# FFN tiles of a decoder layer finished at other points of the last conv slots and of the next stage

**Trace summary.** One profiled execution on the slowest core, in us unless ns is written; L12 is line 12 of the kernel. 1 busy time (PEld: TensorE's weight loads), 2 busy tenths in 40 slices (PEclk: granted clock), 3 DMA queues, 4 the chain that ended last, 5 costly groups with the idle time before them and its releaser, 6 DMA issues. The chain is left out here.

```text
span 2156.9 us, 39825 instructions
## 1 busy us (share of the span) xinstructions
PE 2084.8 (97%) x11264; PEld 1174.6 (54%) x11264; DVE 1663.5 (77%) x1729; ACT 1313.6 (61%) x2429; POOL 492.8 (23%) x972
## 2 busy tenths in 40 slices
PE   9999999999999999999999999999999899988996
PEld 4788775444444444444444444444444477756773
DVE  4333356888999999999989999998998367885786
ACT  0112113778888888888888888888887533443344
POOL 0000000121212212121221212122121452564244
PEclk9999998999999999999999999999999999998997
DMA  4456645456475565665665564655657567744672
GB/s 161 137 156 157 179 127 98 80 117 135 101 135 130 101 139 112 112 138 97 132 137 101 126 136 101 135 128 103 138 110 207 166 251 302 281 172 137 234 259 79
DMA packets 205965, 315.24 MB, mean 146 GB/s; under 512 B 105168, under 2 KB 105168, under 8 KB 193616
## 3 DMA queue, kind: packets, MB, share of 16 engines
q1 hardware_dynamic: 205904, 314.47, 57.9%
HBM read 211.06 MB, written 101.19 MB: 145 GB/s over the span
## 5 line engine op out<-in xcount | busy, mean ns | idle before, releaser
L233 DVE TENSOR_REDUCE neg_max<-psum 128x1 f32<-128x1024 f32 x1024 | 1205.9, 1219 | 139.8 <-PE psum L226 139.7
L612 ACT ACTIVATE probs<-psum 128x512 f32<-128x512 f32 x2048 | 1065.3, 606 | 281.3 <-PE psum L539 277.0
L539 PE MATMUL psum<-q_op,k_op 50*128 50x512 f32 x2048 | 753.7, 452 | 8.1 <-POOLq L683 3.3
L539 PEld LDWEIGHTS psum<-q_op,k_op 50*128 50x128 f32 x2048 | 354.8, 192 | 586.5 <-ACT probs L612 566.3
L226 PE MATMUL psum<-k_op,q_op 48*128 48x512 f32 x2048 | 623.0, 480 | 0.8 <-DVE neg_max L233 0.8
L548 PE MATMUL psum<-probs,v_op 128*32 128x512 f32 x4096 | 549.8, 609 | 5.7 <-ACT probs L612 2.9
L226 PEld LDWEIGHTS psum<-k_op,q_op 48*128 48x128 f32 x2048 | 390.5, 315 | 20.7 <-issue 4.4
L191 PE MATMUL psum<-x_wino,conv_w 128*128 128x512 f32 x1152 | 275.2, 395 | 0.7 <-DMA conv_w<-conv_w_parts_dram 0.7
L191 PEld LDWEIGHTS psum<-x_wino,conv_w 128*128 128x128 f32 x1152 | 214.6, 188 | 46.7 <-issue 1.1
L244 POOL CAST neg_max_parts<-neg_max 128x8 fp32r<-128x8 f32 x128 | 24.5, 191 | 918.8 <-DVE neg_max L233 918.8
L548 PEld LDWEIGHTS psum<-probs,v_op 128*32 128x32 f32 x4096 | 82.6, 108 | 137.3 <-ACT probs L612 69.3
(11 more groups left out here) (104 smaller groups left out, 1665.5 us busy)
## 6 DMA issues: line engine op xcount, KB each, us to landing
q_op<-qk_parts_dram SPq DMA_DIRECT2D x384, 128.0 KB, 4.1
conv_w<-conv_w_parts_dram SPq DMA_DIRECT2D x32, 1536.0 KB, 6.7
qk_parts_dram<-qk_parts SPq DMA_DIRECT2D x128, 256.0 KB, 3.2
k_op<-qk_parts_dram SPq DMA_DIRECT2D x384, 64.0 KB, 4.1
conv_w_parts_dram<-conv_w_parts SPq DMA_DIRECT2D x16, 1536.0 KB, 6.1
attended_dram<-out SPq DMA_DIRECT2D x64, 256.0 KB, 2.2
attended_parts_dram<-o_parts SPq DMA_DIRECT2D x128, 128.0 KB, 2.3
gates<-in_ctx_dram SPq DMA_DIRECT2D x32, 512.0 KB, 7.6
```

The costliest lines, as they stand in the source:

```text
L233: nc.vector.tensor_reduce(ops["max"][b][:, t:t + 1], mem["pair"][t % 2][:], AX_X, ALU.max, negate=True).then_inc(ops["maxed"], 1)
L539: nc.tensor.matmul(score_bank(i, n, j, last), kop[i][r, j // 2, n // 2 * P:(n // 2 + 1) * P], qop[i][r, j // 2, j % 2 * HALF:(j % 2 + 1) * ...
L612: nc.scalar.activation(probs[n % DEEP][:, j, :], score_bank(k, n, j, last), ACT.Exp, scale=SCALE).then_inc(exp_done, 1)
```

**Old kernel.**

| | before |
|---|---|
| time, median of 3 runs | 2157.04 us (2153.88 to 2160.73) |
| the profiled execution | 2158.94 us, span 2156.9 us |
| mean granted clock of TensorE | 0.978 |
| TensorE busy | 2084.8 us, 97% |
| VectorE busy | 1663.5 us, 77% |
| ScalarE busy | 1313.6 us, 61% |
| GpSimd busy | 492.8 us, 23% |
| busy, 1900 to 1980 us (PE / DVE) | 62.7 / 64.7 us of 80 |
| busy, 2120 to 2157 us (PE / DVE) | 16.4 / 25.5 us of 37 |

**Task.**

```python
x = _layernorm(x + attention(x))                      # 32 heads of 16, then the product with wo
# gated convolution: 2 taps, 512 -> 4 * 512 channels
out = uss + conv + bias[None, :, None]
it, ot, gt, ft = jnp.split(out, 4, axis=1)
it, ot, gt, ft = (sigmoid(it), sigmoid(ot), jnp.tanh(gt), sigmoid(ft))
ct = ft * z0c + it * gt
ht = ot * jnp.tanh(ct)
x = _layernorm(x + jnp.concatenate([ht, ct], axis=1))
# FFN
x_int = jnp.clip(jnp.round(x / scale), -127, 127)
w = ternary_weight.astype(jnp.float32) - 1.0
x = _layernorm(x + jnp.einsum('bsi,oi->bso', x_int * scale, w) + bias)
```

**Patch.** The FFN work of each pair is put at other places in all engines' programs. Slots 12 to 15 no longer take tiles s - 6 and s - 4 ahead of their gates; behind the gates of slot 12 tile 7 is taken out and 9 and 10 are rounded, behind those of slot 13 tile 8 is taken out, 11 rounded and 9 taken out, behind those of slot 14 tile 10 is taken out (while ScalarE computes the gate), and behind those of slot 15 tile 12 is rounded. TensorE gets products 8 and 9 and turns 9 and 10 in slot 14, product 10 and turn 11 in slot 15. One tile fewer is left over for `wo_stage(1)` and for the end, where the tiles stand earlier or in another order. The DMA queue's program is unchanged. The diff, without GpSimd's part and the removed `ffn_part` helpers:

```diff
@@ -808,11 +808,14 @@
     WO_TILES = ((0, 0), (0, 1), (1, 0), (1, 1), (0, 2), (1, 2), (0, 3), (1, 3)) + \
         tuple((bi, t) for bi in range(2) for t in range(KC, TT))
     ORDER = (tuple(range(TILES)), (0, 1, 2, 3, 4, 5, 8, 9, 6, 10, 11, 7, 12, 13, 14, 15))
-    O_AT = ({}, {0: 10, 1: 11, 3: 12, 4: 13, 6: 14, 8: 15})
-    R_AT = ({}, {0: 12, 1: 13, 2: 14, 3: 15})
-    TURN_AT = ({}, {4: 12, 5: 13, 7: 14, 8: 15})
-    FFN_AT = ({}, {1: 10, 2: 11, 5: 12, 6: 13, 8: 14, 10: 15})
-    COPY_AT = ({}, {1: 12, 2: 13, 4: 14, 5: 15})
+    O_AT = ({}, {0: 11, 1: 12, 3: 13, 4: 14, 6: 15})
+    R_AT = ({}, {0: 13, 1: 14, 2: 15})
+    TURN_AT = ({}, {2: 12, 4: 13, 6: 14, 7: 15})
+    FFN_AT = ({}, {0: 11, 3: 12, 5: 13, 7: 14, 8: 15})
+    COPY_AT = ({}, {1: 13, 3: 14, 4: 15})
+    O_SLOT = {s: s - 6 for s in range(6, CONVS - 3)}
+    R_SLOT = {s: s - 4 for s in range(4, CONVS - 3)}
+    GAP_O, GAP_R, GAP_LAST = {12: 7, 13: 8, 14: 10}, {12: (9, 10), 13: (11,), 15: (12,)}, {13: 9}
     X_AT = {2: 10, 3: 11, 4: 9, 6: 12, 7: 14, 8: 13, 10: 15}
 
     def wo_tile(pos):
@@ -837,12 +840,17 @@
             if i in O_AT[p]:
                 takes("ffn", p - 1, O_AT[p][i])
             takes("wo", p, pos)
-        for s in range(CONVS + (6 if p else 0)):
-            if s >= 6:
-                takes("ffn", p, s - 6)
-            if s < CONVS and s % 4 >= 2:
+        for s in range(CONVS):
+            if s in O_SLOT:
+                takes("ffn", p, O_SLOT[s])
+            for slots in (GAP_O, GAP_LAST):
+                if s in slots:
+                    takes("ffn", p, slots[s])
+            if s % 4 >= 2:
                 for bi in range(2):
                     takes("ch"[s % 4 - 2], p, s // 4, bi)
+    for q in range(11, TILES):
+        takes("ffn", 1, q)
 
     added = {(0, pos): pos for pos in range(TILES)}
     for q in tuple(range(9)) + tuple(X_AT.values()):
...
@@ -1207,16 +1218,32 @@
                 def convs(p):
                     for s in range(CONVS):
                         m, g = s // 4, s % 4
-                        if s >= 4:
-                            integers(p, s - 4)
+                        if s in R_SLOT:
+                            integers(p, R_SLOT[s])
                         act.wait_ge(gate_in, p * CONVS + s + 1)
                         col = GATES[g] * KC + m
                         A.activation(gin[:, g, :, :], gin[:, g, :, :], ACT.Tanh if g == 1 else ACT.Sigmoid,
                                      bias=cb[:, col:col + 1]).then_inc(gate_out, 1)
-                        if s >= 4:
-                            copy_turned(p, s - 4)
-                        if s >= 6:
-                            apply_ffn(p, s - 6)
+                        if s in R_SLOT:
+                            copy_turned(p, R_SLOT[s])
+                        if s in O_SLOT:
+                            apply_ffn(p, O_SLOT[s])
+                        if s == 12:
+                            integers(p, 9)
+                            apply_ffn(p, 7)
+                            integers(p, 10)
+                        if s == 13:
+                            copy_turned(p, 9)
+                            integers(p, 11)
+                            apply_ffn(p, 8)
+                            copy_turned(p, 10)
+                            apply_ffn(p, 9)
+                        if s == 14:
+                            copy_turned(p, 11)
+                            apply_ffn(p, 10)
+                        if s == 15:
+                            integers(p, 12)
+                            copy_turned(p, 12)
                         if g == 2:
                             act.wait_ge(cell_made, p * KC + m + 1)
                             A.activation(gin[:, 1, :, :], gin[:, 0, :, :], ACT.Tanh).then_inc(tanh_made, 1)
@@ -1230,8 +1257,17 @@
                 convs(0)
                 wo_stage(1)
                 convs(1)
-                for s in range(CONVS, CONVS + 6):
-                    ffn_part(1, s)
+                apply_ffn(1, 11)
+                integers(1, 13)
+                copy_turned(1, 13)
+                apply_ffn(1, 12)
+                integers(1, 14)
+                copy_turned(1, 14)
+                integers(1, 15)
+                apply_ffn(1, 13)
+                copy_turned(1, 15)
+                apply_ffn(1, 14)
+                apply_ffn(1, 15)
 
             @block.tensor
             def _(pe):
@@ -1298,11 +1334,15 @@
                         pe.wait_ge(cw_in[n % 2], (n // 2 + 1) * DMA)
                         for c in range(KC):
                             if c == 1 and s >= 6:
-                                ffn(p, s - 6)
-                            if c == KC - 1 and s >= 5:
+                                ffn(p, 10 if s == 15 else s - 6)
+                            if c == 2 and s >= 14:
+                                turn(p, 9 if s == 14 else 11)
+                            if c == KC - 1 and s == 14:
+                                ffn(p, 9)
+                                turn(p, 10)
+                            if c == KC - 1 and 5 <= s < 14:
                                 turn(p, s - 5)
                             conv_block(p, s, c)
-                    turn(p, CONVS - 5)
 
                 pe.wait_ge(late["wo_made"], 1)
                 wo_stage(0)
@@ -1311,10 +1351,10 @@
                 convs(0)
                 wo_stage(1)
                 convs(1)
-                for q in range(CONVS - 6, TILES):
+                ffn(1, 11)
+                for q in range(12, TILES):
+                    turn(1, q)
                     ffn(1, q)
-                    if CONVS - 4 <= q + 1 < TILES:
-                        turn(1, q + 1)
 
             @block.vector
             def _(dve):
...
@@ -1421,7 +1455,10 @@
                 def convs(p):
                     for s in range(CONVS):
                         m, g = s // 4, s % 4
-                        ffn_part(p, s)
+                        if s in O_SLOT:
+                            out_of_ffn(p, O_SLOT[s])
+                        if s in R_SLOT:
+                            rounded(p, R_SLOT[s])
                         both = gin[:, g, :, :].rearrange("p b (i e) -> p b i e", e=2)
                         dve.wait_ge(conv_full, p * CONVS + s + 1)
                         dve.wait_ge(c_in[g], (p * KC + m + 1) * DMA)
@@ -1430,6 +1467,13 @@
                             both, ALU.add))
                         V.tensor_tensor(both, mem["pair"][s % 2][:].rearrange("p (e b i) -> p b i e", e=2, b=2), both,
                                         ALU.add).then_inc(gate_in, 1)
+                        if s in GAP_O:
+                            out_of_ffn(p, GAP_O[s])
+                        if s in GAP_R:
+                            for q in GAP_R[s]:
+                                rounded(p, q)
+                        if s in GAP_LAST:
+                            out_of_ffn(p, GAP_LAST[s])
                         if g == 2:
                             dve.wait_ge(gate_out, p * CONVS + s + 1)
                             V.tensor_tensor(gin[:, 0, :, :], gin[:, 0, :, :], gin[:, 1, :, :], ALU.mult)
@@ -1454,8 +1498,14 @@
                 convs(0)
                 wo_stage(1)
                 convs(1)
-                for s in range(CONVS, CONVS + 6):
-                    ffn_part(1, s)
+                out_of_ffn(1, 11)
+                rounded(1, 13)
+                out_of_ffn(1, 12)
+                rounded(1, 14)
+                out_of_ffn(1, 13)
+                rounded(1, 15)
+                out_of_ffn(1, 14)
+                out_of_ffn(1, 15)
 
 
 _INS = ["x", "x_t", "wq", "wk", "wv", "vq_t", "vk_t", "vv_t", "wq_b", "wk_b", "wv_b", "vq_b", "vk_b", "vv_b",
```

More of the change, by code:

```diff
@@ L1081, in add_ffb @@
                     G.tensor_tensor(x_at(bi, t), x_at(bi, t), ffb[:], ALU.add).then_inc(x2b_made, 1)
-                def ffn_part(p, s):
-                    if s >= 6:
-                        inv_std("ffn", p, s - 6)
-                    if 0 <= s - 4 < TILES:
-                        add_ffb(p, s - 4)
                 def pad(p):
@@ L1120, in convs @@
                     for s in range(CONVS):
-                        ffn_part(p, s)
+                        if s in O_SLOT:
+                            inv_std("ffn", p, O_SLOT[s])
+                        if s in R_SLOT:
+                            add_ffb(p, R_SLOT[s])
+                        if s in GAP_O:
+                            inv_std("ffn", p, GAP_O[s])
+                        if s in GAP_R:
+                            for q in GAP_R[s]:
+                                add_ffb(p, q)
+                        if s in GAP_LAST:
+                            inv_std("ffn", p, GAP_LAST[s])
                         if s % 4 >= 2:
@@ L1141, in _ @@
                 convs(1)
-                for s in range(CONVS, CONVS + 6):
-                    ffn_part(1, s)
+                inv_std("ffn", 1, 11)
+                add_ffb(1, 13)
+                inv_std("ffn", 1, 12)
```

(5 more changed lines are left out.)

**After the run.** Change in run time: -0.4%.

The changed kernel takes 2148.57 us (median of 5 runs, 2145.02 to 2156.60) beside 2157.04 us (5 runs) before. The ratio is 0.996 with a 95% interval of 0.9942 to 0.9977: 8.5 us faster.

The account below looks back on a forecast made before the run. TensorE bounds each pair up to conv slot 14, then VectorE's in-order queue. Saving 3.5 us per pair (7 us) plus 2.5 us between pairs, 9.5 us in all, gives 2147.5 us, between 2140 and 2156.

Parts of the forecast that it names:

- The slots: Conv slots 14 and 15, each pair: 2.5 us off VectorE's chain, 0.5 us of tile 10 showing, 1.4 us more on TensorE.
- The passage between the pairs: Output projection of pair 1: about half of a 4.3 us wait for a load goes, 2.5 us; tail work 2.85 us less.
- The end: Tail of pair 1: finishing tile 10 and rounding 12 move into gaps behind the gates, 2.85 us less.
- case for a slower kernel: TensorE stalls some 4 us per pair, tail loses its gain as ScalarE normalises tile 11 first; about 2161 us, chance 0.07.
- the sum of 9.5 us: Whole kernel: 3.5 us for each pair, 7 us for two, plus 2.5 us from the load between the pairs.

**Why the prediction was right in its sum and wrong in two of its parts.**

The change makes the kernel 0.4% faster (2148.57 against 2157.04 us; forecast 2147.5). The main cause of the measured gain is that TensorE waits less in the passage from pair 0 to pair 1, because FFN tiles were finished earlier there: a load of attention operands for pair 1 goes out 6.2 us sooner (worth 3.3 to 4.2 us), and the work in its new order is itself further on (2.6 to 3.5 us). From the gates of slot 0 of pair 0 to those of slot 0 of pair 1 the kernel takes 8.6 us less, of 9.05 in all in the traces. With the new order in pair 0 alone and pair 1 as before, it has all of the gain (384.31 us from slot 0 of pair 0 to the end, beside 384.74 with the full change and 393.79 before).

**The slots: right, within 0.4 us.** Forecast: slot 14 is reached 1.4 us later, because TensorE has one more product and one more transposition ahead of it, and from there to slot 15 VectorE saves 2.0 us, as the finishing of tile 9 and the rounding of tile 11 leave (2.5 us) and finishing tile 10 hides all but 0.5 us in the wait for ScalarE's gate. Measured: +1.39 and -2.26 us in pair 0, +1.20 and -1.62 in pair 1. In pair 1 finishing tile 10 shows with 0.9 us and not 0.5, since VectorE waits 0.50 us for its product first. The larger saving in pair 0 is no gain of the order: there the first half of the rounding of tile 11 took 1.10 us before, beside 0.47 in pair 1.

**The passage between the pairs: right in direction, too small.** Forecast were 2.85 us less for a tile fewer, and about half of a 4.3 us wait for a load, 2.5 us, because VectorE seemed nearly as full as TensorE; together 5.35 us. From slot 15 to slot 0 of pair 1 it measured 7.77 us. The term that was too small is the load's: 3.3 to 4.2 us, and 1.0 us of clock behind it that the sum did not have. The chain of waits of the kernel before shows what held that load (start us, us, what):

```profile
1933.65 0.63 POOL rstd L1064
1934.35 0.20 POOL neg_mean_rstd L1066
1934.63 0.83 ACT out L1154
1935.47 0.34 SPq L954
1935.86 0.43 SPq L935
1936.34 0.45 SPq L782
1936.83 8.00 DMA o_lo<-attended_parts_dram
1944.87 5.50 PE psum L191 x12
```

GpSimd's statistics and ScalarE's normalising of tile 12 released its store, the store stood ahead of the load in the DMA queue, the load took 8 us, and TensorE stood still for the last 4.3 of them. The new order takes tile 12 out 13.7 instead of 23.0 us after the gates of slot 15, and the load goes out 25.2 instead of 31.4 us after them; what holds it there now is the entry ahead of it in the queue, which waits until tile 13 is taken out, from 23.6 us on. The kernel before with only the load moved ahead of that store had TensorE past its last wait 3.3 us earlier, and the changed kernel with only the load held back (behind the store of tile 13, so that it goes out at 31.0 us) had it 4.2 us later; the order of the other work is worth 2.6 us with the load late and 3.5 us with it early, among other things because tile 11 is turned inside slot 15 and TensorE no longer waits 5.1 us for its integers: its first product of the output projection starts 1.4 us before the gates of slot 15 instead of 1.1 us behind them. Both parts together are 6.8 us. The last 1.0 us is the clock: the same three output tiles and conv slot took 19.2 us before at a granted clock of 0.70 in their first 10 us, and 18.2 us after at 0.83; in the kernel before with only the load moved, and in the changed kernel with only the load held back, 16.6 us at 1.00. The mean of 0.70 or 0.83 is a mix of the levels 1.2 and 2.4 GHz behind a wait: in the kernel before the products behind the wait for the load start 0.43 us apart, and later 0.23 us at full clock. The Trainium skill (TensorE: Matmul & The Clock Gate, What's actually happening) says that the clock has just these two levels and follows how busy the engine has been; the trace agrees, the clock being low in this passage only in waits and for some microseconds behind them.

**The end: wrong.** Forecast: with tile 10 and rounding 12 out of the tail, 2.85 us less there. Measured: 30.76 us from slot 15 to the end beside 30.75. This is the step that failed, and the runs show where the 2.85 us went. ScalarE works in the order of its program, and the new program has it normalise tile 11 before it makes the integers of tile 13, and tile 12 before those of 14. The prediction named this in its case for a slower kernel, but its sum has no term for it. With the integers of tiles 13 and 14 put ahead of the normalising of tiles 11 and 12, and nothing else changed, the stretch took 28.69 us: 2.07 us less. From the finishing of the first tile of the tail to the end of the kernel it was 22.7 us before, 21.8 after, and 19.7 with the order turned, so the tile is worth 3.0 us, near the forecast 2.85, once its successors don't wait in a queue. The rest, 0.9 us, is lost earlier: from the gates of slot 15 to that first tile VectorE took 8.03 us before and 8.96 after. There the rounding in the gap of slot 15 lets GpSimd add the bias at once, and that add (1.69 us) falls on a sum of VectorE with both inputs in SBUF, which takes 1.64 instead of 0.69 us, while the add takes 1.69 instead of the 1.09 of the kernel before in this slot. The traces of all six kernels agree: where the new order stands, this sum takes 1.64 to 1.67 us, in pair 0 as in pair 1, and where the old order stands, none of these sums takes over 0.75. The kernel with the new order in pair 0 alone shows both, 1.66 us in pair 0 and 0.69 in pair 1. No run took away the add itself, so that it is the cause is argued from this overlap. The Trainium skill (SBUF — State Buffer, SBUF: two separate sides) says that VectorE with two SBUF inputs and GpSimd take a shared pair of ports in turns, each for a whole instruction; the 0.95 us more fits that.

So the sum of 9.5 us was met (9.05 by the stages, 8.5 by the medians) because two errors cancelled, which is luck: the slots of pair 1 and the end gave 0.4 us where 3.5 were counted, and the slots of pair 0 and the passage gave 8.6 us where 6.0 were counted.

What stays open is when a wait is followed by the low clock. A wait of 3.2 us was followed by full clock in one kernel and one of 3.5 by 0.70 in another, so some 2 us of such comparisons (19.2 against 16.6 us for the same work) can go either way.

**What to carry to other kernels.**

When a task is moved between stages, read for every in-order queue what now stands ahead of its next urgent instruction: here two lines of ScalarE's program, in the wrong order, cost 2.1 of the 3.0 us that a whole tile off the tail gave, and a load of 8 us hung behind a store that it had nothing to do with. Look for such a load in the chain of waits first; moving one statement in the DMA queue shortened the passage by 5.8 us in the trace where the whole reordering gave 7.8. Judge a change of 0.4% by stages from a common event, not by the span, and hold them against the medians: with that one statement moved the median fell by only 2.3 us (7.1 less to 0.6 more), and all medians here fell by less than the stages say.

**What was not expected of the hardware.**

- The start of the changed part varied between 1759.3 and 1769.9 us over six profiled executions, 10.6 us, though the code ahead of it does the same work. In the latest of them the granted clock was 0.94 to 0.95 between 200 and 600 us instead of 0.95 to 1.00 in the others. That is not all of it: the next latest, at 1768.6 us, had 0.95 and 0.97 there, as the kernel before with 1763.1. From there on, untouched stages in which TensorE hardly waits repeated within 0.1 us (128.01, 127.99 and 128.02 us for 14 slots in three kernels), while the passage between the pairs, with the same work in three kernels, took 71.25, 71.99 and 72.06 us.
- A wait of TensorE can cost more than its length, and two changes that shorten waits need not add: the load sent earlier gave 5.8 us alone, the new order with the load late 5.1 us, both together 7.8 us, since either alone also brought the stretch behind the last wait from a granted clock of 0.70 to 1.00 and both together only to 0.83.
